# The last tile's layer-2 bias moves ahead of the tile before it, into the other half of its bank

## The diff under test

Tile 3's layer-2 sums move from the first half of `pG` to its second half. `layer2_bias` no longer waits for tile 2's relus; it is issued before `layer2(2)` and not behind it. It raises `sum1`, the semaphore for which tile 2's second relu waits, and the last product of tile 2's layer 1 no longer raises it. Since TensorE works in order, tile 2's sums are complete when the bias product is. The flag `skip_group_check` is for the program's own checks.

```diff
         def sums2(t):
             if t == NT - 1:
-                return pG[:, 0:C1 // 2, :].rearrange("b s n -> b (s n)")
+                return pG[:, C1 // 2:C1, :].rearrange("b s n -> b (s n)")
             return pH[:, C1 // 2:C1, :].rearrange("b s n -> b (s n)")
...
                         last = pe.matmul(sums(t, n), w1z_s[:, j, n * P:(n + 1) * P], zT[:, t, j, :],
                                          start=False, stop=(j == NJ - 1), skip_group_check=True)
-                    if n % (C1 // 2) == C1 // 2 - 1:
+                    if n % (C1 // 2) == C1 // 2 - 1 and (t, n) != (NT - 2, C1 - 1):
                         last.then_inc(sum1, 1)
 
             def layer2_bias():
 
-                pe.wait_ge(act1, 2 * (NT - 1))
-                pe.matmul(sums2(NT - 1), ones[:, :], b2_s[0:1, :], start=True, stop=False)
+
+                pe.matmul(sums2(NT - 1), ones[:, :], b2_s[0:1, :], start=True, stop=False,
+                          skip_group_check=True).then_inc(sum1, 1)
...
                     last = pe.matmul(sums2(t), h1[:, k, :], w2_s[:, k, :],
-                                     start=(k == 0 and t < NT - 1), stop=(k == C1 - 1))
+                                     start=(k == 0 and t < NT - 1), stop=(k == C1 - 1),
+                                     skip_group_check=(t == NT - 1))
...
             layer1(2, 1, C1)
             layer1_dense(3)
+            layer2_bias()
             layer2(2)
-            layer2_bias()
             layer1(3)
             layer2(3)
```

## The computation

```python
e = jnp.stack([tbl_0[ids[:, 0]], ..., tbl_25[ids[:, 25]]], axis=1)     # 512 x 26 x 128
T = jnp.concatenate([dense[:, None, :], e], axis=1)
Z = jnp.einsum('bnd,bmd->bnm', T, T)
z = Z[:, iu0, iu1]                                  # 351 products, i < j
h = jnp.concatenate([z, r_dense], axis=1)           # 512 x 479
h = jnp.maximum(h @ W_top1 + b_top1, 0.0)           # 512 x 512
h = jnp.maximum(h @ W_top2 + b_top2, 0.0)           # 512 x 256
y = h @ W_top3                                      # 512 x 1
```

## Baseline

| what | value |
|---|---|
| time, median of 3 runs | 106.93 us (106.82 to 107.09) |
| the profiled execution's own time | 107.2 us |
| its span | 105.5 us |
| TensorE matmul busy | 99.2 us, 94% of the span |
| VectorE busy | 76.1 us, 72% |
| ScalarE busy | 42.1 us, 40% |
| GpSimd busy | 63.2 us, 60% |
| TensorE's share of the chain that ended last | 85% |
| granted TensorE clock | 1.0 of full |

### Its profile

The page is one execution under the profiler, slowest core; times in us unless marked ns, Lnnn a source line. Parts: engine busy times, 40 slices in busy tenths (PEclk is TensorE's granted clock), DMA queues, the critical chain, the costliest instruction groups (busy, mean ns, idle before and its releaser), DMA issues.

```text
span 105.5 us, 2876 instructions
## 1 busy us (share of the span) xinstructions
PE 99.2 (94%) x992; PEld 70.1 (66%) x996; DVE 76.1 (72%) x199; ACT 42.1 (40%) x100; POOL 63.2 (60%) x72
## 2 busy tenths in 40 slices
PE   4969999999999999999899999999999999996991
PEld 4914445454545544454796658999899999995780
DVE  5469999999999999999957940089709960199401
ACT  2750495432231504050707816089109931194020
POOL 3677777777777777777777777777777730000000
DMA  0979986575565898932112111221112110000000
GB/s 13 228 261 371 376 301 159 216 166 200 120 233 103 272 354 300 377 120 61 51 51 57 53 51 51 75 59 53 55 52 60 50 50 6 0 0 0 6 0 1
DMA packets 7073, 13.21 MB, mean 125 GB/s; under 512 B 2049, under 2 KB 4354, under 8 KB 7058
## 3 DMA queue, kind: packets, MB, share of 16 engines
q1 hardware_dynamic: 3506, 6.77, 19.3%
q0 software_dynamic: 2080, 4.26, 14.6%
q10 hardware_dynamic: 1472, 1.99, 5.6%
HBM read 13.02 MB, written 0.00 MB: 123 GB/s over the span
## 4 chain that ended last, share of the span: by engine, by line
PE 85%; DMA 4%; ACT 4%; SPq 1%; issue 1%; DVE 1%; DVEq 0%; ACTq 0%
PE pZ L337 15%; PE pZ L319 13%; PE pZ L314 13%; PE pZ L309 13%; PE pT L288 5%; PE pH L384 5%; DMA raw<-small 4%; PE pH L367 3%; ACT zT L532 3%; PE pT L367 3%; PE pG L367 3%; PE pH L356 2%; PE pG L384 2%; PE pG L309 1%; PE pG L356 1%
## 5 line engine op out<-in xcount | busy, mean ns | idle before, releaser
L271 POOL DMA_INDIRECT rows<-tbl,idx x65 | 62.4, 959 | 21.4 <-issue 19.5
L472 DVE TENSOR_SCALAR hot<-ids_all,row_s 128x512 bf16<-128x512 int16 x78 | 25.5, 396 | 1.4 <-DMA ids_all<-ids_small 1.4
L532 ACT ACTIVATE vec<-pZ 128x512 f32<-128x512 f32 (+1 forms) x8 | 10.4, 1304 | 30.2 <-PE pZ L319 30.2
L532 ACT ACTIVATE zT<-pZ 30x96 f32<-30x96 f32 (+2 forms) x56 | 13.3, 237 | 16.2 <-PE pZ L337 15.4
L482 DVE COPY zT<-pZ 30x96 f32<-30x96 f32 (+1 forms) x16 | 4.2, 260 | 17.1 <-PE pZ L337 17.0
L309 PE MATMUL pZ<-hot,raw 128*128 128x512 bf16 x61 | 15.2, 386 | 1.1 <-DMA raw<-small 1.0
L337 PE MATMUL pZ<-vec 128*64 128x54 f32 x512 | 15.8, 223 | 0.4 <-ACT vec L532 0.4
L337 PEld LDWEIGHTS pZ<-vec 128*64 128x64 f32 x512 | 15.3, 138 | 1.2 <-issue 1.1
L314 PE MATMUL pZ<-hot,rest 128*128 128x512 bf16 x63 | 15.1, 379 | 0.1
L319 PE MATMUL pZ<-hot,low 128*128 128x512 bf16 x64 | 15.1, 379 | 0.0
L461 DVE TENSOR_TENSOR rest<-raw 128x1024 f32<-128x1024 f32 x10 | 12.6, 1264 | 0.9 <-DMA raw<-small 0.9
(11 more groups left out here) (55 smaller groups left out, 78.2 us busy)
## 6 DMA issues: line engine op xcount, KB each, us to landing
raw<-small SPq DMA_DIRECT2D x9, 512.0 KB, 6.0
rows<-tbl SPq DMA_DIRECT2D x128, 0.5 KB
ids_all<-ids_small SPq DMA_DIRECT2D x9, 128.0 KB, 5.4
rows<-tbl,idx POOLq DMA_INDIRECT x65, 3.6
w1z_s<-w1z ACTq DMA_DIRECT2D x1, 768.0 KB, 7.0
w_s<-w ACTq DMA_DIRECT2D x1, 512.0 KB, 4.7
raw<-small SPq DMA_DIRECT2D x1, 384.0 KB, 4.6
dnT<-dense SPq DMA_DIRECT2D x1, 256.0 KB, 6.7
```

The costliest lines, as they stand in the source:

```text
L271: pool.indirect_dma_start(rows[:, t, f, :], None, tables[f], bass.IndirectOffsetOnAxis(ap=idx[:, t, f:f + 1], axis=0)).then_inc(got[t][c], 16)
L472: dve.tensor_scalar(hot[:, n % RING, :], ids_all[:, o, :], row_s[:, k:k + 1], None, ALU.is_equal).then_inc(hot_done, 1)
L532: return act.activation(to, of, ACT.Copy)
```

## Forecast, written ahead of the run

The prediction took one chain over TensorE to bound the kernel's end, with VectorE's spread as the new limit there after the change. 98.44 - 98.00 = 0.44 us saved, so 106.93 - 0.44 = 106.49 us, range 106.25 to 106.80.

## On the chip

The kernel needs nearly the same time, 0.34% less.

The changed kernel takes 106.65 us (median of 22 runs), beside 107.03 us for the kernel before (22 runs as well). The ratio is 0.9966, 95% interval 0.9950 to 0.9983: 0.36 us of 107.03 saved, with 0.18 to 0.54 us inside the interval. The median lies in the range forecast, and the direction is as forecast.

What follows compares the result with a forecast made beforehand.

Steps and rivals of the forecast that it cites:

- The bias passes fit into the idle time and do not delay the relus: Before tile 2's layer 2: bias passes run 94.97 to 95.66 in TensorE's idle 0.93 us; second relu starts at 95.74 anyway.
- VectorE's last copy becomes the limit, so not 0.62 but 0.44 us come back: Before tile 3's layer 1: VectorE's copy ends at 97.95; with 0.05 us handoff TensorE restarts at 98.00, not 98.44.
- Everything behind keeps its durations and shifts: From tile 3's layer 1 to the store: layer 1, relu, layer 2, VectorE's last product and store all shift by 0.44 us.
- The strongest way to the other side: Tile 2's layer 2: a late bias signal pushes the second relu past about 96.9; a 0.7 us stop gives about 107.2 us.
- The size: Whole kernel: a gain of 0.44 us, from 106.93 to 106.49 us.
- Over or within 0.3%?: Whole kernel: faster by over 0.3% (0.32 us) 0.74, within 0.3% 0.20, slower by over 0.3% 0.06.

## Looking back

### Why the prediction was right

**Main cause.** Two passes of a bias product, 0.62 us in the chain of the kernel before, stood between tile 2's layer 2 and tile 3's layer 1 on TensorE. The change runs them in 0.93 us in which TensorE was idle for a relu. Only part of the 0.62 us comes back, because VectorE's last masked copy, which tile 3's layer 1 also needs, ended 0.49 us before TensorE got there. From tile 2's first relu to the store the traces show 8.15 us before and 7.72 us after, 0.43 us less; timed, the kernel goes from 107.03 to 106.65 us, ratio 0.9966 (0.9950 to 0.9983).

- *The bias passes fit into the idle time and do not delay the relus.* Held. They ran 95.63 to 96.32, in front of the second relu at 96.48, which kept its 0.28 us behind the first; the idle time left was 0.31 us. The first relu was held by ScalarE's copies of tile 3's products, as forecast, but these are fourteen and not the twelve that the prediction names (91.91 to 95.43 in the kernel before); no term of the sum uses their number. With the product left out altogether the stretch was 7.74 us and the ratio 0.9971 (0.9949 to 0.9993): in its new place it is free.
- *VectorE's last copy becomes the limit, so not 0.62 but 0.44 us come back.* Held. VectorE's last copy started at 98.46, tile 3's layer 1 at 98.74, and the handoff was 0.04 us beside the 0.05 us assumed. With two more VectorE copies (0.55 us) in the changed kernel the stretch grew by 0.58 us to 8.30 us; with the same copies in the kernel before it grew by 0.14 us, to 8.29 us. Before, VectorE had 0.44 us to spare in the end of the kernel; after, it has none. The added copies stood in the last part of VectorE's spread, behind the end of ScalarE's copies, which in the changed kernel came at 96.19, just as VectorE needed it. So what the runs show as the limit is VectorE's copies from there on, 96.21 to 98.70. What it would bring to shorten them was not run.
- *Everything behind keeps its durations and shifts.* Held. Layer 1 took 2.94 us in both traces, the next layer 2 1.89 us, VectorE's last product 0.42 us.
- *The strongest way to the other side: a signal so late that layer 2 stops in its middle.* The prediction feared this if the bias product held up the second relu for long. It did not happen; tile 2's layer 2 took 1.99 us in both. Its second half, due about 1.0 us after its start at 96.64, needed the second relu, which was through at 96.86: an estimate from these numbers leaves nearly 0.8 us of slip. The prediction put the bound at about 96.9 in the times of the kernel before; by that time the relu would have to end, and it ended at 96.12 there, so a slip of 0.77 us would have been enough.
- *Does the other half of the bank matter?* The prediction gave it no term. With that half alone, and the bias in its old place, the stretch was 8.16 us and the ratio 1.0015 (0.9982 to 1.0049): no effect of its own.
- *The size.* The tail gave 0.43 us by the traces and 0.38 us in the medians; the forecast was 0.44. The forecast time, 106.49, stood on a median of before of 106.93 from three runs; over 22 runs that median is 107.03, which is most of the 0.16 us between 106.49 and 106.65 (107.03 - 0.44 is 106.59).
- *Over or within 0.3%?* The prediction gave 0.74 to a gain above 0.3% and 0.20 to one within it. The runs do not settle this: 0.3% of 107.03 is 0.32 us; the ratio says 0.36 us, and its interval begins at 0.18 us.

Why the second half and the signal are in the change at all: the bias product now writes a bank in which tile 2's sums still wait for the second relu. The Trainium skill (PSUM — Partial Sum Buffer, section "PSUM bank collisions raise a hardware error") says that TensorE writing and ScalarE reading one bank on the same partitions at once is an error even at different columns, so that waits are to be kept by bank. No run here lets the two overlap, so none shows it. That is a reason for the relu to wait for the bias product, and the trace prices the wait: none, since the product ended 0.16 us ahead of the relu.

The Trainium skill says on the same page (PSUM — Partial Sum Buffer, section "The four PSUM rules") that the first product of a sum clears marks over the whole bank and no data. Here the bias product, flagged as a start, leaves tile 2's finished sums beside it to be read by the relu; none of them is added to any more. The trace holds times and no data, so it cannot show this.

### What to carry to other kernels

- Work that depends on nothing late, such as a bias that opens a sum, belongs in idle time of the engine ahead of the wait, and not behind it. Its worth is not its duration but the slack of the next limit: read, for the instruction that moves forward, when each of its other inputs is ready (here 0.44 us of 0.62).
- Where a change is small beside the scatter of whole runs, compare a stretch that begins at an event which the change does not move and ends at the last instruction, and check by the other durations that nothing else in it differs. Here the span grew by 0.3 us while that stretch shrank by 0.43 us.
- A cost added to the engine suspected as the limit, in both kernels, shows slack directly: 0.14 us in one and 0.58 us in the other for the same two copies.

### What was not expected of the hardware

In the profiled execution of the changed kernel TensorE waited 0.6 us, until 86.40, for rows gathered by GpSimd's indirect transfers, and in that of the kernel before it did not: GpSimd's last gather started at 85.13 in the one and at 84.24 in the other. The traces of the four further kernels show no such wait. In three of them the last gather started at 83.97 to 84.08. In the fourth, an unusually long execution (109.13 us) of the kernel before with two VectorE copies added, it started at 85.83, but there TensorE came later as well. So the gathers, with GpSimd 60% busy over the span, come close enough to the end to hold TensorE in some executions. What sets them late was not tried, and how much of the scatter (106.12 to 107.50 us in all but one run of the changed kernel) comes from them stays open.

That long execution lost its time elsewhere. From 6.76 us on, fourteen of its products that pick embedding rows took 5.20 us beside 3.23 us in the trace of the kernel before, the first six of them 630 ns each on average beside 381 ns, with a granted clock of 1.0 in the rows of both. These 1.97 us, less the 0.19 us by which they started earlier, are the whole 1.79 us by which it was late when tile 3's products were done. Why they were slow stays open.
